# Product with V of a group of four units as one block, and reciprocals of row sums spread by one transposition

### What is the reference?

```python
# x: (16, 1024, 256), adj: (16, 1024, 1024), fp32, H = 8 heads of HD = 32
q, k, v = heads(h @ W_q.T), heads(h @ W_k.T), heads(h @ W_v.T)
scores = einsum('bhid,bhjd->bhij', q, k) / sqrt(HD) + einsum('bij,h->bhij', adj, W_e[:, 0])
scores = where(adj != 0, scores, -inf)
attn = softmax(scores, axis=-1)
out = einsum('bhij,bhjd->bhid', attn, v)      # heads joined, then @ W_o.T
x = layernorm(x + out @ W_o.T)                # layer 0: the change is here
# three more layers with products adj @ x (layer norms, softplus, relu) follow
```

### What was edited?

The product with V of a group is one block of all eight column tiles in one turn, where it was two of four tiles in two neighbouring turns. VectorE writes each reciprocal 32 times, into a tile of 128 columns with two buffers; one transposition on TensorE replaces four products with the identity. The result of a group is taken out one turn sooner, as `OUT_LAG` follows the number of steps.

```diff
@@ -50,7 +50,7 @@
     DMA_HEADS = (2, 6)
     POOL_HEADS = H - len(DMA_HEADS)
     PT_SLOTS = 6
-    AV_STEPS = ((0, 4), (4, 8))
+    AV_STEPS = ((0, 8),)
     EARLY_ADJ = 3
     LAG = 2
     AV_LAG = LAG + G + 1
@@ -108,7 +108,7 @@
 
         neg_max = sb("neg_max", [P, UNITS])
         row_sum = sb("row_sum", [P, UNITS])
-        row_inv = sb("row_inv", [P, UNITS])
+        row_inv = sb("row_inv", [P, 2, G, HD])
         r_bc = sb("r_bc", [P, 2, P])
         bn6 = sb("bn6", [P, NT, 6])
         mv = sb("mv", [P, NT, 2])
@@ -833,8 +833,8 @@
                     if n >= G + 1 and (n - G - 1) % G == 0 and (n - G - 1) // G < GROUPS:
                         g = (n - G - 1) // G
                         dve.wait_ge(probs.sem, probs.at(b, G * g + G))
-                        nc.vector.reciprocal(row_inv[:, G * g:G * g + G], row_sum[:, G * g:G * g + G])\
-                            .then_inc(rinv_done.sem, 1)
+                        nc.vector.reciprocal(row_inv[:, g % 2, :, :], row_sum[:, G * g:G * (g + 1)].unsqueeze(2)
+                                             .to_broadcast([P, G, HD])).then_inc(rinv_done.sem, 1)
                     if 0 <= n - UNITS - LAG < EARLY_ADJ:
                         adjT_low(n - UNITS - LAG)
                     if n >= OUT_LAG and (n - OUT_LAG) % G == 0 and (n - OUT_LAG) // G < GROUPS:
@@ -1101,12 +1101,9 @@
                     if 0 <= g < GROUPS and step == len(AV_STEPS) - 1:
 
                         pe.wait_ge(rinv_done.sem, rinv_done.at(b, g + 1))
-                        for r in range(G):
-                            u = G * g + r
-                            last = nc.tensor.matmul(rinv_ps[HD * r:HD * (r + 1), :],
-                                                    row_inv[:, u:u + 1].to_broadcast([P, HD]), ident,
-                                                    start=True, stop=True)
-                        last.then_inc(av.sem, 1)
+
+                        nc.tensor.transpose(rinv_ps, row_inv[:, g % 2, :, :].rearrange("p g c -> p (g c)"), ident)\
+                            .then_inc(av.sem, 1)
                     if LAG <= n < UNITS + LAG:
                         u = n - LAG
                         pe.wait_ge(probs.sem, probs.at(b, u + 1))
```

### What does the profiler show before the change?

How to read it: one execution, slowest core, us unless ns; L and a number is a source line. 1 busy time by engine, 2 the same in 40 slices (tenths; PEclk the granted TensorE clock), 3 DMA queues, 4 the chain that set the end, 5 groups by cost and what they waited for, 6 DMA issues and landing times.

```text
span 4830.8 us, 108587 instructions
## 1 busy us (share of the span) xinstructions
PE 4717.3 (98%) x43520; PEld 3873.3 (80%) x43520; DVE 3231.4 (67%) x6546; ACT 2712.5 (56%) x5634; POOL 2456.9 (51%) x2362
## 2 busy tenths in 40 slices
PE   7999999999999999999999999999999999999998
PEld 5888888788887888878888778887787877878777
DVE  6749577495774947659486584865849568495673
ACT  5729357293662836638275382754828448284571
POOL 6528274372743728447183472835628255282651
PEclk9999999999999999999999999999999999999999
DMA  5132041320413204132130321303113031220410
GB/s 161 53 92 85 10 140 45 96 80 12 143 41 101 76 23 136 36 105 80 34 120 32 110 75 44 115 28 116 69 49 111 27 121 65 67 97 23 125 52 9
DMA packets 202277, 362.78 MB, mean 75 GB/s; under 512 B 26672, under 2 KB 127792, under 8 KB 201776
## 3 DMA queue, kind: packets, MB, share of 16 engines
q1 hardware_dynamic: 201776, 355.84, 23.1%
HBM read 104.08 MB, written 16.78 MB: 25 GB/s over the span
## 4 chain that ended last, share of the span: by engine, by line
PE 89%; POOL 5%; DVE 2%; ACT 2%; issue 1%; SPq 1%; DMA 0%; POOLq 0%; DVEq 0%
PE psum L1121 19%; PE psum L1098 11%; PE psum L1078 9%; PE psum L1016 9%; PE psum L1018 9%; PE psum L1017 9%; PE psum L1261 5%; PE psum L1036 4%; PE psum L1167 4%; PE psum L1044 2%; PE psum L1183 2%; PE psum L1024 1%; POOL rstd L467 1%; PE psum L1200 1%; PE psum L1238 1%; PE psum L1106 1%
## 5 line engine op out<-in xcount | busy, mean ns | idle before, releaser
L820 DVE CUSTOM_DVE_ANT_0 row<-psum,row,we_neg 128x1024 f32<-128x1024 f32 x1024 | 1304.4, 1275 | 35.9 <-DMA row<-adj_sided 18.9
L629 ACT ACTIVATE row<-row,neg_max 128x1024 f32<-128x1024 f32 x1024 | 1173.3, 1146 | 76.4 <-DVE neg_max L820 74.8
L1121 PE MATMUL psum<-ident,row 128*128 128x128 f32 x8192 | 1101.2, 278 | 20.0 <-ACT row L629 19.8
L1121 PEld LDWEIGHTS psum<-ident,row 128*128 128x128 f32 x8192 | 923.7, 142 | 206.5 <-issue 113.3
L537 POOL COPY row<-adj_sided 128x1024 f32 x768 | 784.0, 1044 | 187.6 <-PE psum L1121 180.8
L830 DVE COPY pT<-psum 128x512 f32<-128x512 f32 x1024 | 703.8, 687 | 103.4 <-PE psum L1121 103.2
L1078 PE MATMUL psum<-ks,qs 96*128 96x512 f32 x2048 | 732.8, 440 | 33.2 <-DVE neg_max L820 25.0
L464 POOL TENSOR_SCALAR var_e<-mv 128x4 f32<-128x4 f32 x192 | 38.8, 202 | 1334.9 <-DVE mv L857 1328.3
L639 ACT ACTIVATE pT<-psum 128x512 f32<-128x512 f32 x1024 | 599.0, 585 | 99.8 <-PE psum L1121 99.2
L1016 PE MATMUL psum<-z_lo,adjT_hi 128*128 128x256 f32 x2048 | 601.3, 294 | 0.0
L1017 PE MATMUL psum<-z_hi,adjT_hi 128*128 128x256 f32 x2048 | 579.3, 283 | 0.0
(11 more groups left out here) (128 smaller groups left out, 7637.6 us busy)
## 6 DMA issues: line engine op xcount, KB each, us to landing
row<-adj_sided SPq DMA_DIRECT2D x256, 512.0 KB, 3.0
adj_n<-in_adj_dram SPq DMA_DIRECT2D x64, 1024.0 KB, 7.2
x<-in_x_dram SPq DMA_DIRECT2D x32, 1024.0 KB, 6.0
ks<-k_hi SPq DMA_DIRECT2D x256, 128.0 KB, 2.5
qs<-q_hi SPq DMA_DIRECT2D x512, 64.0 KB, 2.5
ks<-k_lo SPq DMA_DIRECT2D x128, 128.0 KB, 2.5
qs<-q_lo SPq DMA_DIRECT2D x256, 64.0 KB, 2.0
out_dram<-y_out SPq DMA_DIRECT2D x32, 512.0 KB, 3.2
```

Of the source, the lines that this page charges most:

```text
L629: nc.scalar.activation(row[:, u % ROW_SLOTS, :], row[:, u % ROW_SLOTS, :], ACT.Exp, scale=-1.0, bias=neg_max[:, u:u + 1], accum_out=row_su ...
L820: nc.vector.tensor_tensor_reduce(row[:, n % ROW_SLOTS, :], score_pair(n), row[:, n % ROW_SLOTS, :], we_neg[:, n % H:n % H + 1], 3e38, ALU. ...
L1121: last = nc.tensor.transpose(pT_bank(k)[:, i * P:(i + 1) * P], row[:, u % ROW_SLOTS, j * P:(j + 1) * P], ident)
```

### What were the times without the change?

| | |
|---|---|
| time, median of 3 | 4829.88 us (4829.81 to 4831.78) |
| profiled execution | 4832.8 us, span 4830.8 us |
| busy, share of the span | PE 98%, DVE 67%, ACT 56%, POOL 51% |
| chain that ended last | PE 89%, POOL 5%, DVE 2%, ACT 2% |
| granted TensorE clock | 0.994 |
| product with V (L1098), PE | 16384 instructions, busy 553.4 us |
| reciprocals spread (L1106), PE | 2048 instructions, busy 102.8 us |
| reciprocals (L836), DVE | 256 instructions, 167 ns each |

### What did the forecast say?

The prediction took VectorE, at about 7.6 us a group, as the new limit after TensorE's 7.90; some 0.28 us gained times 256 groups is 72 us, plus a few us at graph ends: 4756 us, 8 in 10 between 4728 and 4802.

### Did it help?

Run time went up by 1.2%.

The changed kernel takes 4890.61 us (4889.91 to 4891.99) against 4830.81: ratio 1.0124, interval 1.0107 to 1.0142 (medians of four runs each). It is slower by about 60 us, where 74 us less were forecast. The span of the profiled execution is 4890.0 us at a granted clock of 0.994, the clock of the kernel before.

The account below looks back on a forecast made before the run.

Parts of the forecast that it names:

- VectorE's new work: In the attention loop, the reciprocal writing 128 elements instead of 4 was to take about 0.3 us, 0.13 more than 0.17.
- the forecast's own sum for VectorE: VectorE's floor for a group of four units: 7.48 to 7.56 us plus 0.13 for the wide reciprocal, about 7.6.
- TensorE's saving: In each group, one transposition for eight spreading passes saves 0.23 us and the single block 0.15, leaving about 7.5 us.
- That one engine's sum is the period: For a group in the attention loop, the limit passes from TensorE (7.90 us, then 7.5) to VectorE at about 7.6.
- The way to the other side: The 2 us block in one turn starves VectorE: period 8.1 us, 4880 us in all; slower was given 0.10.

### Why was the prediction wrong?

The main cause is the reciprocal of 128 elements in each partition. It takes 0.94 us where that of 4 took 0.17, and it makes VectorE the engine that sets the pace: in 60 us of the attention VectorE is busy for all 60.00, and a group of four units takes 8.18 us instead of 7.90. With the reciprocals written once instead of 32 times (the other 124 columns stay at a constant, so this kernel leaves the spreading out), and everything else of the change kept, it took 4838.8 us instead of 4890.6.

- *VectorE's new work.* The forecast priced the wide reciprocal like a multiplication of the same 128 elements, 0.3 us, so 0.13 more. This is the step that failed: it holds VectorE 0.85 us where the short one held it 0.09. With 0.76 in place of 0.13 the forecast's own sum for VectorE, 7.48 to 7.56 without the wide reciprocal, becomes 8.24 to 8.32 us, close to the 8.18 measured. From 4 to 128 elements the duration grows by 939 - 167 = 772 ns, about 6.2 ns for each element on average. The trace shows less, 6.2, but bears out that a reciprocal costs several times an element of a plainer operation: the logits, 1024 elements in 1.27 us, take about 1.2 ns each.
- *TensorE's saving.* The forecast had 7.5 us of TensorE's own steps in a group, 0.23 saved by the transposition and 0.15 by the block; after the change they add up to 7.51. The sum was right by luck, since its parts were not: the transposition alone took the group from 7.90 to 7.80 us, and the block took TensorE's steps from there to 7.51. It came to nothing, since TensorE doesn't set the period any more.
- *That one engine's sum is the period.* The forecast took the larger of two engines' sums. With the reciprocals written once VectorE has 0.40 us to spare, and TensorE needs 7.51, yet the group takes 7.95 us. There the trace shows a loop through three engines without slack: transposition behind the block, VectorE's copy and logits, ScalarE's exponential, TensorE's transposition three turns later, scores, the whole block. With the block cut in two turns again the same kernel had a period of 7.80 us and took 4804.9 us instead of 4838.8. So the block cost 34 us in this pair, and the block alone in the kernel before made it 4864.8 us, 0.74% longer. That the block costs time is shown. That the loop is the reason is read from the trace and not shown by a run: the one run meant to cut it, in which VectorE's copy in the turn of the block was left to the next turn, opened another wait, for PSUM banks, and took 5016 us.
- *The whole.* Added one after the other, each against the runs of the kernel before beside it, the single transposition without the spreading is worth -24.6 us (4804.85 against 4829.44), the block in one turn +34.0, and the 32-fold reciprocals +50.4 on top: +59.8 us together. The prices hold for this order only: added alone to the kernel before, the 32-fold reciprocals cost 164 us (4995.14), as VectorE then works 8.30 us in a group and still waits 0.28 for a transposition.
- *The way to the other side* was named at 4880 us, as VectorE starving behind the block. The time came out close by luck: in the changed kernel VectorE doesn't starve at all; it never stops, and a wait for what follows from VectorE's results holds TensorE instead. Only with the short reciprocals does VectorE wait behind the block, 0.50 us with the block alone. The chance of 0.10 was too small because two risks stood behind it, not one.

What stays open is a spreading that costs neither engine much. A copy on VectorE did it in 0.21 us undisturbed, but it collided with GpSimd, and the three kernels with it took 4912 to 5042 us.

### What carries over to other kernels?

Price an operation by a row of that operation: a reciprocal isn't a multiplication, and computing 32 equal ones to save a broadcast moves the broadcast's cost to VectorE, which here had no room for it. When several engines are nearly full, as here (VectorE 57 and ScalarE 56 of 60 us), add up not only each engine's work but also the loops that go through all of them in their program orders; here a long block in one turn lay whole in such a loop, and with the block in two turns TensorE waited for nothing. A saving on the engine that sets the pace is worth only the distance to the next limit: TensorE's 0.39 us a group came to nothing here, since VectorE's 8.18 us, and without the wide reciprocal the loop's 7.95, lie above the 7.90 of before.

### What did the runs show of the hardware?

- A copy of 128 fp32 elements within SBUF on VectorE took from 207 to 2651 ns. The long ones, where looked at, ended just behind an operation of GpSimd that had begun before. Not every operation of GpSimd did this: in the middle of one of 3.65 us a copy took 0.22 us. The wide reciprocals, in the same place, stayed within 929 to 951 ns.
- Passing from 32-column to full-width weights on TensorE shows as an idle 0.20 us of the weight load. It stood behind the four reciprocal products before, and stands ahead of the one transposition after: with two turns the second half of the product with V held TensorE 1.01 us instead of 0.89. So the transposition saved 0.10 us of a group and not the 0.23 of the forecast.
